# Nine zero products at the head of TensorE, expert transfers behind landed -max transfers, and new orders for all engines

## The edit

`WARM` goes from 0 to 7, and the product of zeros behind the angle products (`fl`) from one to two, so nine products of zeros stand ahead of the projections where one stood. A new tuple gives for each expert transfer the -max transfer that has to have landed before it is issued, and GpSimd waits for it. The orders of all five engines are new, and with them the banks. The eight first steps still take their maxima from float32 operands; their products now go to three pairs of banks and then a fourth, where they used two pairs by turns. `wc.0`, the product of the output weights, moves from between the first maxima to behind `ex.2`. No step is dropped, and the arithmetic stays the same apart from some steps that move from one engine to another.

```diff
-WARM = 0
+WARM = 7
 DIRECT = (3,)
+EXPERT_BEHIND = (3, 4, 5, 6, 6)
...
 PE_ORDER = """
-an.0@0,1 fl.1@7 kp.0@2 pq.0@3 kp.1@0 qr.0@1 pq.1@0 mf.0@2,3 mf.1@4,5 wc.0@1 mf.2@2,3 mf.3@4,5 mf.4@2,3 nt.0@1
-mf.5@4,5 mf.6@2,3 mf.7@4,5 nt.1@1 ex.0@6,7 mx.8@2,3 ex.1@0,1 mx.9@4,5 vp.0@6 nt.2@7 mx.10@0,1 ex.2@2,3 ex.3@4,5
...
+an.0@0,1 fl.2@7 kp.0@2 pq.0@3 kp.1@4 qr.0@2 pq.1@3 mf.0@4,5 mf.1@0,1 mf.2@2,3 mf.3@4,5 mf.4@0,1 mf.5@2,3 nt.0@4
+mf.6@6,7 mf.7@0,1 nt.1@4 vp.0@5 ex.0@6,7 mx.8@2,3 ex.1@4,5 mx.9@0,1 ex.2@6,7 nt.2@2 mx.10@4,5 ex.3@2,3
...
 POOL_ORDER = """
...
-rq.0 rq.1 n1.0 n1.1 mq.7 c2.0 ar.0 hi.0 lo.0 c2.1 n1.2 c2.2 hi.1 lo.1 hi.2 ng.0 lo.2 hi.3 lo.3 hi.4 lo.4 le.0
-hi.5 le.1 lo.5 om.0 le.2 le.3 hi.6 le.4 om.1 hi.7 lo.7 hi.8 pw.0 om.2 lo.9 gd.0 cb.1 bi.0 sf.0 pw.1 gd.1 pw.2
...
+rq.0 rq.1 n1.1 n1.0 c2.0 hi.0 ng.0 ar.0 c2.1 lo.0 n1.2 hi.1 lo.1 c2.2 hi.2 lo.2 hi.3 lo.3 le.0 hi.4 lo.4 le.1
+hi.5 lo.5 om.0 hi.6 lo.6 le.2 le.3 le.4 om.1 hi.8 lo.8 hi.9 lo.9 om.2 e1.0 pw.0 h1.0 gd.0 s2.0 pw.1 pw.2 gd.1
...
             def load_expert(k):
+                g = EXPERT_BEHIND[k]
+                pool.wait_ge(neg_placed[g % NEG_RING], 16 * (g // NEG_RING + 1))
                 if k == 3:
```

More of the change, by code:

```diff
@@ L49 @@
 GROUPS = ((0, 2), (2, 2), (4, 4), (8, 4), (12, 4), (16, 4), (20, 4), (24, 4), (28, 2), (30, 2))
-WARM = 0
+WARM = 7
 DIRECT = (3,)
+EXPERT_BEHIND = (3, 4, 5, 6, 6)
 PE_ORDER = """
-an.0@0,1 fl.1@7 kp.0@2 pq.0@3 kp.1@0 qr.0@1 pq.1@0 mf.0@2,3 mf.1@4,5 wc.0@1 mf.2@2,3 mf.3@4,5 mf.4@2,3 nt.0@1
-mf.5@4,5 mf.6@2,3 mf.7@4,5 nt.1@1 ex.0@6,7 mx.8@2,3 ex.1@0,1 mx.9@4,5 vp.0@6 nt.2@7 mx.10@0,1 ex.2@2,3 ex.3@4,5
-mx.11@6,7 mx.12@0,1 ex.4@2,3 ex.5@4,5 mx.13@6,7 ex.6@2,3 nt.3@0 ex.7@4,5 mx.14@0,1 mx.15@6,7 pv.0@2 mx.16@4,5
@@ L58 @@
[L58 to L62, removed]
@@ L63 @@
-ga.2@6 ct.2@7 u0.1@1 ex.30@2,3 ex.31@4,5 pv.12@7 pv.13 pv.14 pv.15 u2.1@6 u0.2@4 y0.0@5 y1.0@7 ys.0@6 u1.1@2
-cc.3@3 ct.3@4 u1.2@5 u2.2@2 ga.3@7 u1.3@6 u0.3@4 ys.1@2 u2.3@3 y0.1@1 su.0@2 ys.2@0 y1.1@3 y0.2@5 y1.2@1 su.1@4
-y0.3@0 ys.3@3 y1.3@1 su.2@5 su.3@3
+an.0@0,1 fl.2@7 kp.0@2 pq.0@3 kp.1@4 qr.0@2 pq.1@3 mf.0@4,5 mf.1@0,1 mf.2@2,3 mf.3@4,5 mf.4@0,1 mf.5@2,3 nt.0@4
+mf.6@6,7 mf.7@0,1 nt.1@4 vp.0@5 ex.0@6,7 mx.8@2,3 ex.1@4,5 mx.9@0,1 ex.2@6,7 nt.2@2 mx.10@4,5 ex.3@2,3
+mx.11@0,1 wc.0@6 ex.4@4,5 ex.5@2,3 mx.12@6,7 mx.13@0,1 ex.6@4,5 mx.14@6,7 nt.3@2 pv.0@3 ex.7@0,1 mx.15@4,5 pv.1
@@ new lines @@
+mx.16@0,1 ex.8@6,7 mx.17@4,5 pv.2 nt.4@2 ex.9@6,7 mx.18@0,1 pv.3 ex.10@6,7 mx.19@4,5 ex.11@0,1 ex.12@2,3
+mx.20@6,7 mx.21@4,5 pv.4@0 ex.13@2,3 mx.22@6,7 nt.5@1 pv.5 ex.14@2,3 mx.23@4,5 ex.15@6,7 pv.6 mx.24@2,3
+ex.16@4,5 mx.25@6,7 nt.6@1 pv.7 ex.17@4,5 mx.26@2,3 cc.0@1 ex.18@6,7 mx.27@4,5 ex.19@2,3 pv.8@1 ex.20@6,7
+mx.28@4,5 ex.21@2,3 nt.7@0 pv.9 ex.22@6,7 mx.29@4,5 ex.23@2,3 pv.10 ex.24@6,7 mx.30@4,5 ex.25@2,3 nt.8@0 pv.11
+ex.26@6,7 mx.31@4,5 ct.0@0 cc.1@1 u2.0@2 u1.0@3 ex.27@6,7 ex.28@4,5 ex.29@0,1 nt.9@3 ga.0@2 ga.1@3 u2.1@6
@@ L66 @@
+cc.2@7 u1.1@4 ct.1@5 u0.0@6 ct.2@7 ga.2@2 ex.30@4,5 ex.31@0,1 pv.12@6 pv.13 pv.14 pv.15 u1.2@7 u0.1@2 u0.2@3
+u2.2@6 y0.0@0 y1.0@2 cc.3@1 ct.3@3 y0.1@7 u2.3@1 ys.0@3 ga.3@0 y1.1@6 u1.3@1 u0.3@2 su.0@3 ys.1@0 ys.2@7 y0.2@2
+y1.2@1 y0.3@0 su.1@7 y1.3@1 ys.3@2 su.2@0 su.3@2
 """
 ACT_ORDER = """
-ka.0 ka.1 qa.0 mq.0 mq.1 mq.3 c0.0 kk.0 kk.1 c0.1 c1.0 mq.4 mq.5 c1.1 wt.0 mq.6 qq.0 c0.2 nr.0 c1.2 nr.1 pr.0
-pr.1 nr.2 vt.0 pr.2 pr.3 pr.4 pr.5 nr.3 pr.6 pr.7 pr.8 pr.9 nr.4 pr.10 pr.11 pr.12 nr.5 pr.13 pr.14 pr.15 pr.16
@@ L70 @@
-nr.6 pr.17 cv.0 pr.18 pr.19 cd.0 pr.20 pr.21 pr.22 pr.23 r0.0 pr.24 nr.8 pr.25 pr.26 sr.0 gx.0 r1.0 cv.1 pr.27
-pr.28 pr.29 cd.2 gx.1 pr.30 sr.2 pr.31 cb.2 gx.2 h0.0 sq.0 r2.1 s0.0 r1.1 cv.3 cb.3 r2.2 h1.1 r0.3 gx.3 r1.3
-r2.3 sq.3 h2.3 h1.2 h1.3 s0.2 s0.3
+ka.1 qa.0 ka.0 mq.0 mq.1 c0.0 kk.0 mq.2 c0.1 mq.4 mq.5 c1.1 mq.6 mq.7 c1.0 kq.5 nr.0 qq.4 c0.2 c1.2 nr.1 vt.0
+pr.0 pr.1 nr.2 pr.2 pr.3 wt.0 pr.4 pr.5 pr.6 nr.3 pr.7 pr.8 nr.4 pr.9 pr.10 pr.11 pr.12 pr.13 nr.5 pr.14 pr.15
+pr.16 nr.6 pr.17 pr.18 pr.19 pr.20 pr.21 pr.22 pr.23 pr.24 pr.25 pr.26 cv.1 cd.0 r1.0 pr.27 pr.28 pr.29 gx.0
@@ L73 @@
+h2.0 cd.1 cd.2 r0.0 sr.1 h2.1 cb.2 pr.30 gx.1 pr.31 sq.1 sq.0 gx.2 r0.1 r0.2 cv.3 cd.3 r2.2 h1.2 r2.3 h2.3 sr.3
+gx.3 r0.3 r1.3 h0.3 h1.3 s0.2 s1.3
 """
 SP_ORDER = """
-kq.2 kk.3 kq.5 qq.4 kk.4 qq.3 qq.1 nd.0 rr.4 rr.2 rr.5 nd.1 nd.2 rr.3 rr.1 rr.0 nd.3 nd.4 nd.5 nd.6 nd.7 nd.8
+kq.2 qq.3 kk.1 kk.3 kk.4 qq.1 qq.0 nd.0 rr.3 rr.2 rr.4 nd.1 rr.1 rr.5 rr.0 nd.2 nd.3 nd.4 nd.5 nd.6 nd.7 nd.8
 nd.9 st.0 st.1 st.2 st.3
@@ L78 @@
 DVE_ORDER = """
[L79 to L84, removed]
+tk.0 tq.0 tk.1 rk.0 tq.1 mq.3 tr.0 rf.0 rf.1 rf.2 rf.3 rf.4 rf.5 rf.6 rf.7 rm.8 rm.9 rm.10 rm.11 rm.12 rm.13
+rm.14 rm.15 rm.16 rm.17 rm.18 t1.0 rm.19 rm.20 rm.21 rm.22 rc.0 rm.23 t2.0 rm.24 rm.25 rm.26 cv.0 rm.27 t1.1
+hi.7 rc.1 lo.7 rm.28 nr.7 t2.1 cb.0 rm.29 rm.30 nr.8 t1.2 rc.2 rm.31 r2.0 va.0 cb.1 nr.9 t2.2 sr.0 r2.1 cv.2
+r1.1 va.1 si.0 bi.0 tp.0 ix.0 h1.1 pk.0 h0.0 sr.2 va.2 si.1 si.2 t1.3 pa.0 rc.3 tp.1 bi.2 om.3 ix.1 t2.3 tp.2
+pk.1 r1.2 cb.3 s0.0 sq.2 va.3 ba.0 s1.0 s0.1 ix.2 s1.1 pk.2 b2.0 si.3 pa.2 s2.3 a2.0 ba.1 ba.2 tp.3 ix.3 pk.3
+s1.2 s0.3 b2.1 a2.1 ba.3 b2.2 a2.2 no.0 b2.3 a2.3 no.1 no.2 no.3
 """
 POOL_ORDER = """
-rq.0 rq.1 n1.0 n1.1 mq.7 c2.0 ar.0 hi.0 lo.0 c2.1 n1.2 c2.2 hi.1 lo.1 hi.2 ng.0 lo.2 hi.3 lo.3 hi.4 lo.4 le.0
-hi.5 le.1 lo.5 om.0 le.2 le.3 hi.6 le.4 om.1 hi.7 lo.7 hi.8 pw.0 om.2 lo.9 gd.0 cb.1 bi.0 sf.0 pw.1 gd.1 pw.2
-pa.0 ff.0 sq.1 bi.1 sq.2 e1.0 e1.1 e1.2 s2.1 sf.1 s2.2 om.3 h2.1 pa.1 ff.1 h0.2 pw.3 gd.3 h2.2 pa.2 sf.2 bi.3
-ff.2 h0.3 s2.3 sf.3 ff.3 e1.3 v2.0 p2.0 v2.1 p2.1 v2.2 p2.2 v2.3 p2.3
+rq.0 rq.1 n1.1 n1.0 c2.0 hi.0 ng.0 ar.0 c2.1 lo.0 n1.2 hi.1 lo.1 c2.2 hi.2 lo.2 hi.3 lo.3 le.0 hi.4 lo.4 le.1
+hi.5 lo.5 om.0 hi.6 lo.6 le.2 le.3 le.4 om.1 hi.8 lo.8 hi.9 lo.9 om.2 e1.0 pw.0 h1.0 gd.0 s2.0 pw.1 pw.2 gd.1
+s2.1 sf.0 gd.2 bi.1 sf.1 s2.2 sf.2 ff.0 h0.1 e1.1 e1.2 h0.2 pa.1 ff.1 pw.3 h2.2 gd.3 bi.3 v2.0 ff.2 sq.3 sf.3
+pa.3 ff.3 e1.3 p2.0 v2.1 p2.1 v2.2 p2.2 v2.3 p2.3
 """
```

## The computation

```python
x = L0_attn_hidden_states                       # (8, 512, 128) float32
x = _layernorm(x + _L0_attn_ref(x, Wq, Wk, Wv, Wo), axis=-1)
x = _layernorm(x + _L0_ffn_ref(x, gate_w, expert_bias, w_up, w_down, shared_w_up, shared_w_down), axis=-1)
...
q = q * cos + rotate_half(q) * sin              # 16 heads of 8, rotary; k the same
attn = jnp.einsum('bhsd,bhtd->bhst', q, k) / scale
attn = jax.nn.softmax(attn, axis=-1)
out = jnp.einsum('bhst,bhtd->bhsd', attn, v)    # then the output projection Wo
...
scores = jax.nn.sigmoid((xf @ gate_w.T).astype(jnp.float32))
_, sel = jax.lax.top_k(scores + expert_bias, TOP_K)          # 2 of 8 experts, hidden width 176
h = jnp.square(jax.nn.relu(h.astype(jnp.bfloat16)))          # h: grouped product with w_up
...
hs = jnp.square(jax.nn.relu(xf @ shared_w_up.T))             # shared expert
```

## Baseline

| what | before |
|---|---|
| time, median of 3 runs | 83.77 us (83.75 to 83.99) |
| profiled execution, own time | 83.49 us |
| its span, slowest core | 81.7 us (80.8 to 81.7 over the cores) |
| TensorE matmul busy | 69.6 us (85%) |
| VectorE busy | 66.4 us (81%) |
| ScalarE busy | 54.1 us (66%) |
| GpSimd busy | 33.2 us (41%) |
| chain that ended last | TensorE 54%, VectorE 12%, issue 9%, GpSimd 7%, DMA 7%, ScalarE 5% |

### One profiled run, no edit

The page is one execution under the profiler, slowest core; times in us unless marked ns, Lnnn a source line. Parts: engine busy times, 40 slices in busy tenths (PEclk is TensorE's granted clock), DMA queues, the critical chain, the costliest instruction groups (busy, mean ns, idle before and its releaser), DMA issues.

```text
span 81.7 us, 2885 instructions; the slowest of 8 cores (80.8 to 81.7 us)
## 1 busy us (share of the span) xinstructions
PE 69.6 (85%) x1098; PEld 49.5 (61%) x1098; DVE 66.4 (81%) x130; ACT 54.1 (66%) x100; POOL 33.2 (41%) x87
## 2 busy tenths in 40 slices
PE   0199999899796699979899999899999899999800
PEld 0056554322473357756667777589989799999700
DVE  4884599899999999988989988599783478688870
ACT  0750437340779975776768999799989396997300
POOL 7910249980200104147030020313459567495850
PEclk9999999999999999999999999999999999999996
DMA  1719304772201200455913000000000000000013
GB/s 41 241 41 172 99 0 128 212 206 72 59 8 34 64 2 8 38 92 78 135 17 36 2 8 4 2 9 0 1 8 0 8 0 0 8 0 0 0 41 87
DMA packets 4820, 4.01 MB, mean 49 GB/s; under 512 B 1192, under 2 KB 4296, under 8 KB 4808
## 3 DMA queue, kind: packets, MB, share of 16 engines
q1 hardware_dynamic: 3192, 2.44, 11.2%
q0 software_dynamic: 848, 0.75, 7.0%
q10 hardware_dynamic: 768, 0.64, 2.8%
HBM read 2.72 MB, written 0.26 MB: 37 GB/s over the span
## 4 chain that ended last, share of the span: by engine, by line
PE 54%; DVE 12%; issue 9%; POOL 7%; DMA 7%; ACT 5%; POOLq 1%; ACTq 0%
PE ps L477 16%; PE ps L458 8%; PE ps L419 7%; DVE negmax L791 6%; PE ps L431 5%; ACT probs L654 4%; PE ps L391 4%; DMA tab_sb<-in_tab 4%; DMA kq_op<-negrow 3%; DVE negmax L796 3%; POOL hid L1111 3%; PE ps L515 2%; PE ps L371 2%; PE ps L526 1%; PE ps L486 1%
## 5 line engine op out<-in xcount | busy, mean ns | idle before, releaser
L654 ACT ACTIVATE probs<-ps 128x1024 f32<-128x1024 f32 x32 | 31.2, 1017 | 4.3 <-PE ps L458 4.1
L796 DVE TENSOR_REDUCE negmax<-ps 128x2 f32<-128x1024 f32 x24 | 28.0, 1212 | 1.8 <-PE ps L431 1.6
L477 PE MATMUL ps<-probs,v_op 128*32 128x128 f32 x512 | 17.0, 275 | 0.4 <-issue 0.3
L477 PEld LDWEIGHTS ps<-probs,v_op 128*32 128x32 f32 x512 | 13.4, 109 | 2.3 <-issue 1.4
L458 PE MATMUL ps<-kq_op 64*128 64x128 bf16 x256 | 12.1, 217 | 1.7 <-ACT probs L654 0.9
L458 PEld LDWEIGHTS ps<-kq_op 64*128 64x128 bf16 x256 | 7.9, 94 | 6.0 <-ACT probs L654 2.2
L1042 POOL CAST negpart<-negmax 128x8 bf16<-128x8 f32 (+1 forms) x9 | 1.7, 189 | 22.5 <-DVE negmax L796 18.7
L791 DVE TENSOR_REDUCE negmax<-ps 128x2 f32<-128x1024 f32 x8 | 9.6, 1222 | 0.6 <-PE ps L419 0.4
L431 PE MATMUL ps<-kq_op 64*128 64x512 bf16 x48 | 9.1, 380 | 0.9 <-DVE negmax L796 0.5
L419 PE MATMUL ps<-roped,masked_q 64*128 64x512 f32 x32 | 8.7, 630 | 0.7 <-DVE negmax L791 0.5
L689 ACT ACTIVATE relu_bf<-ps 128x512 bf16<-128x512 f32 x8 | 4.7, 598 | 2.4 <-PE ps L526 2.3
(11 more groups left out here) (130 smaller groups left out, 135.8 us busy)
## 6 DMA issues: line engine op xcount, KB each, us to landing
kq_op<-parts SPq DMA_DIRECT2D x9, 64.0 KB, 2.1
post_sb<-in_post SPq DMA_DIRECT2D x1, 524.0 KB, 4.6
kq_op<-parts SPq DMA_DIRECT2D x2, 192.0 KB, 3.0
xt<-in_x_t SPq DMA_DIRECT2D x1, 256.0 KB, 3.2
kq_op<-parts ACTq DMA_DIRECT2D x2, 128.0 KB, 2.3
kq_op<-parts SPq DMA_DIRECT2D x2, 128.0 KB, 2.7
upm<-in_up_main POOLq DMA_DIRECT2D x1, 256.0 KB, 4.0
dnm<-in_down_main POOLq DMA_DIRECT2D x1, 256.0 KB, 4.1
```

The source lines that it names most:

```text
L477: m = mm(dst[rows:rows + VCOLS, P * a:P * (a + 1)], v_op[:, t, 2 * pair_of(a, i) + w, :], probs[:, q % RING, j, P * t:P * (t + 1)], start= ...
L654: nc.scalar.activation(probs[:, q % RING, 2 * (n % 2):2 * (n % 2) + 2, :], two_banks("ex", n), ACT.Exp, scale=SCALE).then_inc(probs_ready, 1)
L796: nc.vector.tensor_reduce(negmax[:, n, :], two_banks("mx", n), AX.X, ALU.max, negate=True)\
```

## On the chip

New time over old: 1.043, so slower.

| what | before | after |
|---|---|---|
| time, median | 83.76 us (83.57 to 83.99, 6 runs) | 87.45 us (87.09 to 88.16, 6 runs) |
| ratio | | 1.043, 95% interval 1.0372 to 1.0488 |
| profiled execution, own time | 83.49 us | 87.09 us |
| its span, slowest core | 81.7 us | 85.3 us |
| TensorE matmul busy, slowest core | 69.6 us | 78.4 us |

The account below looks back on a forecast made before the run. The prediction took TensorE to bound the opening, then VectorE and later TensorE. An opening about 1.1 us earlier and 0.2 from banks, with waits and tail 0, was put at about -1.2 us: 83.77 to 82.6 us, range 81.5 to 83.7.

Parts of the forecast that it names:

- zeros ahead of the table bring the fast rate to the first key projection: Opening: seven zero products raise TensorE's rate by about the first key projection, saving 0.85 us there; first maxima about 1.1 us earlier.
- this earlier start is carried through: After the opening: VectorE, then TensorE, sets the pace, so the first maxima's start about 1.1 us earlier is kept.
- the new order of the tail counts for nothing: Tail: its new order can move the end by half a microsecond either way; counted as 0.
- more pairs of banks return 0.2 us: First maxima, 14 to 24 us: more bank pairs return at most the 0.4 us VectorE idled; counted as 0.2.
- the waits ahead of the expert transfers cost nothing: Expert transfers: waits fall on GpSimd, which has much idle time, and weights are wanted only after about 51 us; counted 0.
- The way to a slower kernel that was named: Attention steps or tail: new orders and held GpSimd keep VectorE or TensorE waiting 1.6 us beyond the gain; 84.2 us.
- The chance for slower: Whole kernel: chance 0.15 of slower, beside 0.75 faster and 0.1 within 0.3%.

Follow-up runs that it names:

- first and second set of runs: First: zeros added to the kernel before, removed or cut to three in the changed one; second: pause or five zeros; kernel before 83.96 and 84.13 us.
- the third: Four kernels on one chip: before 83.91 us, new orders without seven zeros 81.77, old orders with them 89.65, changed kernel 87.70.

## Looking back

### Why the prediction was wrong

The main cause of the slowdown is that the granted TensorE clock falls to 0.81 of the full rate on some pairs of cores (0 and 1, 2 and 3, and so on), between 8.5 and 11.5 us in every trace that shows it, and stays there to the end. In the changed kernel a fallen core spans 85.3 us and a core that keeps its clock 78.3 us (medians over the six executions of the comparison); the time is that of the slowest of eight cores, so one fallen pair in an execution is enough. The seven zero products bring it on: on one chip, with all four kernels run side by side, the changed kernel had a fallen pair in 6 of 7 executions and took 87.70 us; without the seven zeros it had none in 6 and took 81.77 us; the kernel before had none in 10 and took 83.91 us; and the kernel before with the seven zeros had one in 8 of 8 and took 89.65 us.

- That zeros ahead of the table bring the fast rate to the first key projection: right in kind, and too large in size. On core 7 the projection took 0.86 us where it had taken 1.71, and the first maxima started 1.2 us earlier; over the eight cores of the traces the median start moved from 10.6 to 9.8 us, so 0.7 us earlier, where 1.1 us was forecast, in part because on five of the eight the fast rate came only during the first key projection.
- That this earlier start is carried through, because VectorE and then TensorE set the pace: this is the step that failed. It held only for cores that kept their clock, and there the seven zeros gave 0.5 us of span under the new orders (79.0 to 78.5 us) and 1.2 us under the old ones (81.0 to 79.8 us). On the fallen cores the same instructions were longer (value products 307 against 275 ns, maxima products 431 against 378 ns), TensorE was busy for 78.4 us, against 69.1 to 71.9 us on the other cores, and it was just the engine with no slack: 23.92 of 24 us busy from 36 to 60 us. The prediction took the clock of the kernel before as given. Its profile showed 0.98 to 1.00 on all cores, and no row in it showed the fall.
- That the new order of the tail counts for nothing: mis-sized. The new orders alone, with one more zero product behind the angles, made the kernel 2.1 us faster (83.91 to 81.77 us). Of the spans compared (81.7 and 80.1 us) 0.8 us is an earlier end of attention and 0.8 us a shorter tail.
- That more pairs of banks return 0.2 us of VectorE's idle time from 14 to 24 us: borne out as far as seen. VectorE was busy for 9.60 to 9.81 us of the 10 on the cores before, and for 10.00 on all eight with the new orders and no zeros. The forecast's own terms, 1.1 and 0.2 us, add up to 1.3 us and not to the 1.2 that was taken off; this changes nothing of the outcome.
- That the waits ahead of the expert transfers cost nothing: borne out as far as seen. GpSimd waited for landed -max transfers (4.5, 3.7 and 2.7 us on a core with full clock), and that core had a span of 77.3 us. The waits were not removed alone.
- The way to a slower kernel that was named, engines held up by the new orders and the expert waits, is not what happened. The chance for slower was set at 0.15 with the wrong reason.

Cause and chance have to be kept apart. That the zeros raise the number of fallen pairs is shown twice, on two chips, with the old orders (15 of 16 pairs against 3 of 32, then 17 of 32 against 0 of 40) and once with the new ones (17 of 28 against 0 of 24). In an earlier set of runs on the other chip, though, the new orders without the seven zeros had fallen pairs in 4 of 5 executions (7 of 20 pairs) and the old ones in 2 of 8, so the new orders may come nearer to the fall, and the chip or the moment plays a part. How large the share of the orders is stays open. It is open too whether the early fast rate, the unbroken run or the mere amount of work matters: with seven zeros and then a pause of 1.4 us, which took the early fast rate away on seven of the eight cores traced, 5 of 16 pairs fell, and with three zeros, on the other chip, 1 of 16. Nor does an early fast rate settle which pair falls: in one trace of the changed kernel cores 4 and 5, whose first maxima started at 8.76 and 9.94 us, kept their clock beside cores 6 and 7 (9.49 and 9.62 us), which fell. No trace shows a fall in a kernel without an early head of zeros, so when it came there is not known.

On the level itself, the Trainium skill, page "TensorE: Matmul & The Clock Gate", Part 1, has a peak-current limiter that takes the array to 13/16 of 2.4 GHz, 1.95 GHz, and holds it while the load lasts. The measured 0.81 from 10 us to the end agrees with that level. The page says that it takes a whole die of four cores. The runs here differ: single pairs fell beside undisturbed pairs of the same die, and the measurement decides. The page also says that all-zero operands do not trip it; every traced fall came on real operands, after 8.5 us, well after the last zero product. That the zeros act by bringing the real work forward to the fast rate fits these rows, and is argued, not shown; the falls with the pause speak rather against it.

### What to carry to other kernels

The kernel before, with TensorE busy for 85% of the span, had a fallen pair in 3 of 25 executions, and its profile, taken in another execution, shows nothing of it. So ahead of adding work to TensorE, even of zeros, look at the clock and span of every core in every execution, not at the slowest core's page alone. Here a warm-up that gained 0.5 to 1.2 us on a core cost about 7 us on others, and the slowest core decides. When several things change at once, run the four combinations side by side on one chip: here the orders were worth -2.1 us and the zeros +5.9 us on top of them, and neither could be read from the whole.

### What the runs showed of the hardware

- TensorE's granted clock has three levels here. Besides 1.00 and 0.81, a third is seen on some cores after TensorE had been idle. On core 0 of the changed kernel it waited 1.54 us for a -max transfer at about 24 to 25 us (the first line, from the timeline); the rows behind it have the same columns as above:

```profile
25.34 0.63 PE L459 MATMUL ps<-kq_op 64*128 64x128 bf16 x16 [1.54 <-DMA kq_op<-negrow]
...
24.00:26.00 2.00, 0.67 (x18) 0.61 (x20) 0.80 (x1) 0.45 (x2) 0.39 (x2) 1.00 0.14 35
26.00:28.00 2.00, 1.47 (x14) 0.51 (x10) 1.78 (x2) 2.00 (x3) 0.00 (x0) 0.73 0.00 0
28.00:30.00 2.00, 2.00 (x36) 1.53 (x35) 1.71 (x2) 0.75 (x2) 0.00 (x0) 0.50 0.00 0
30.00:32.00 2.00, 2.00 (x51) 1.43 (x49) 1.21 (x1) 1.02 (x1) 0.80 (x1) 0.92 0.04 10
```

  It is 0.50, so 1.2 GHz, and by 32 us the clock is back. This core spans 80.4 us, against the median of 78.3 of the cores that were not fallen. In the three sets of executions of the changed kernel 18 of the 70 cores that did not fall had a mean clock below 0.98 and a median span of 80.05 us, the other 52 one of 78.0 us; without the seven zeros none of 74 was below 0.98 (median span 78.9 us). In the kernel before 35 of 190 such cores had it too, but were no longer for it (80.9 against 81.1 us). So these drops may be why the zeros gained only 0.5 us in the median under the new orders; that was not tested. After the fall to 0.81 no core read more than that again in any of the traces.
- The column of the granted clock reads 1.00 in the opening although the first key projection takes twice the time there that a later product of the same size takes (1.71 against 0.86 us), so in that stretch the length of a known product tells the rate and the column does not.
- The 0.81 comes to pairs of cores: in none of the 80 executions with every core's clock on record did one core of a pair fall without the other, and a die could have one pair fallen and one not.
- Kernels without the seven zeros are not free of it: in the first and second set of runs the kernel before had 5 fallen pairs of 60, in the third 0 of 40; the new orders without the zeros had 7 of 20 on one chip and 0 of 24 on the other.
- The fall costs less than the clock says: at 0.81 the value products were 12% longer and the maxima products 14%, and a core's span grew from 78.3 to 85.3 us, 9%.
